# Edge weights of a graph layer emptied from PSUM one tile at a time instead of two

## The edit

VectorE empties the weights of a group in four operations of one tile (128 x 256) each, one behind the addition of each of the four tiles, in place of two operations of two tiles (128 x 512) behind the second and third addition. The semaphore s_wev counts four per group, so its two waiters wait for other numbers: SyncE for the store of a group and TensorE ahead of the next weights in the same banks.

```diff
             def store(i, u, last):
...
-                    sp.wait_ge(s_wev, g_ * 2 + 2)
+                    sp.wait_ge(s_wev, g_ * 4 + 4)
...
-            def evacuate(i, g_, k, h):
-
-                if h == 0:
+            def evacuate(i, g_, k, at):
+
+                if at == 0:
                     dve.wait_ge(s_wt, g_ + 1)
                     if not (isinstance(i, int) and i == 0):
                         dve.wait_ge(s_wd[k], i * 16)
-                src = bank[(2 if k % 2 == 0 else 6) + h][:, :].rearrange("p (t b f) -> p t b f", t=2, b=2)
-                by = rec[:, bass.ds(g_ * GM + h, 3), :][:, 0:3:2, R_SH:R_ONE + 1:R_ONE - R_SH]
-                v.tensor_tensor(wout[:, k, h:h + 3:2, :].rearrange("p t (b f) -> p t b f", b=2), src,
-                                bcast(by.unsqueeze(3), [P, 2, 2, 2 * MUL]), ALU.mult).then_inc(s_wev, 1)
+                h, pair = at % 2, at // 2
+                src = bank[(2 if k % 2 == 0 else 6) + h][:, pair * 4 * MUL:(pair + 1) * 4 * MUL]
+                by = rec[:, bass.ds(g_ * GM + pair * 2 + h, 1), :][:, 0, R_SH:R_ONE + 1:R_ONE - R_SH]
+                v.tensor_tensor(wout[:, k, pair * 2 + h, :].rearrange("p (b f) -> p b f", b=2),
+                                src.rearrange("p (b f) -> p b f", b=2),
+                                bcast(by.unsqueeze(2), [P, 2, 2 * MUL]), ALU.mult).then_inc(s_wev, 1)
...
                 add(i, u)
-                if at == 1:
-                    evacuate(i, g_, k, 0)
-                if at == 2:
-                    evacuate(i, g_, k, 1)
+                evacuate(i, g_, k, at)
...
             def weights(g_, k, pair):
                 if pair == 0:
-                    wait(pe, s_wev, g_ * 2 - 2)
+                    wait(pe, s_wev, g_ * 4 - 4)
```

## The computation

```python
# first graph layer
XF = jnp.matmul(x, filters)
msgs = edge_weight[:, None] * XF[edge_col]
out = jax.ops.segment_sum(msgs, edge_row, num_segments=N_NODES)
...
# second graph layer: the weights of the edges
h = jax.nn.silu(edge_attr @ fc_w1 * (1.0 / np.sqrt(float(NUM_BASIS))))
h = jax.nn.silu(h @ fc_w2 * (1.0 / np.sqrt(64.0)))
w = h @ fc_w3 * (1.0 / np.sqrt(64.0))
wA, wB, wC, wD = jnp.split(w, 4, axis=1)
...
m0a = wA * es * sh0
```

## The kernel as it stood

| | before |
|---|---|
| median of 3 runs | 3161.34 us |
| profiled execution | 3159.8 us |
| span of its profile | 3158.1 us |
| granted TensorE clock, mean | 0.814 |
| TensorE matmul busy | 2015.4 us (64%) |
| VectorE busy | 1794.6 us (57%) |
| ScalarE busy | 990.2 us (31%) |
| GpSimd busy | 1494.0 us (47%) |
| evacuations of the weights (L733) | 159.4 us in 232 operations |
| additions (L741) | 134.4 us in 464 operations |
| gathers of this stage (L583) | 441.0 us in 464 issues |

### Profiler output for the unedited kernel

One profiled execution on the slowest core, in us unless ns is written; L12 is line 12 of the kernel. 1 busy time (PEld: TensorE's weight loads), 2 busy tenths in 40 slices (PEclk: granted clock), 3 DMA queues, 4 the chain that ended last, 5 costly groups with the idle time before them and its releaser, 6 DMA issues. The chain is left out here.

```text
span 3158.1 us, 56147 instructions
## 1 busy us (share of the span) xinstructions
PE 2015.4 (64%) x15416; PEld 1440.0 (46%) x15416; DVE 1794.6 (57%) x3852; ACT 990.2 (31%) x3085; POOL 1494.0 (47%) x1511
## 2 busy tenths in 40 slices
PE   5440000078887888797688679966666565647997
PEld 1330000044444444665543368855555555635664
DVE  7620000045555545476489968878888887575332
ACT  1000000044444444232243300036555555412332
POOL 0877777766777666000000000057777777002554
PEclk8555555577899777788899889989999999858999
DMA  3100000065566557200001155456666667242333
GB/s 144 46 6 6 6 7 6 6 210 192 192 203 201 192 188 173 52 0 18 24 27 35 37 113 112 104 196 200 198 199 198 198 198 179 29 152 78 58 58 46
DMA packets 168999, 338.53 MB, mean 107 GB/s; under 512 B 41032, under 2 KB 103739, under 8 KB 168376
## 3 DMA queue, kind: packets, MB, share of 16 engines
q1 hardware_dynamic: 100280, 197.37, 19.5%
q0 software_dynamic: 68608, 139.81, 18.4%
HBM read 244.09 MB, written 92.96 MB: 107 GB/s over the span
## 5 line engine op out<-in xcount | busy, mean ns | idle before, releaser
L583 POOL DMA_INDIRECT e_g<-y_rows,dst_all x464 | 473.0, 1019 | 655.8 <-POOLq L1400 512.3
L583 POOL DMA_INDIRECT g<-z_rows,dst_all x464 | 441.0, 951 | 185.7 <-issue 131.4
L339 POOL DMA_INDIRECT rec_sorted<-rec_in,row x416 | 422.7, 1016 | 200.8 <-issue 130.7
L2004 ACT ACTIVATE e_ohs<-e_oh,rec 128x64 f32<-128x64 f32 x1392 | 359.3, 335 | 273.6 <-PE bank L2079 155.5
L2073 PE MATMUL bank<-e_prod,e_oh 128*64 128x128 f32 x928 | 196.2, 294 | 257.5 <-DVE e_prod L2035 234.2
L741 DVE TENSOR_TENSOR acc<-acc,bank 128x129 f32 x464 | 134.4, 290 | 295.5 <-PE bank L804 217.1
L765 PE MATMUL bank<-ident,e_attr 128*128 128x128 f32 x29 | 11.1, 383 | 443.0 <-ACT e_attr L655 443.0
L804 PE MATMUL bank<-g,oh 128*64 128x129 f32 x1856 | 231.5, 338 | 94.3 <-DVE acc L741 73.3
L714 DVE MEMSET acc<- 128x6579 f32 x1 | 5.5, 5541 | 435.2 <-issue 435.2
L2035 DVE TENSOR_TENSOR e_prod<-e_w,e_g 128x384 f32<-128x384 f32 x464 | 236.7, 551 | 0.0
L2046 DVE TENSOR_TENSOR acc<-acc,bank 128x256 f32 x464 | 193.2, 416 | 61.3 <-DVE acc L2046 58.1
(11 more groups left out here) (429 smaller groups left out, 5069.9 us busy)
## 6 DMA issues: line engine op xcount, KB each, us to landing
w_rows<-e_wout SPq DMA_DIRECT2D x116, 512.0 KB, 3.4
e_w<-w_rows SPq DMA_DIRECT2D x116, 512.0 KB
mx_shf<-q_rows SPq DMA_DIRECT2D x192, 125.0 KB, 3.2
ex_w<-in_L_ffn_W SPq DMA_DIRECT2D x16, 512.0 KB, 10.2
g<-z_rows,dst_all POOLq DMA_INDIRECT x464
e_g<-y_rows,dst_all POOLq DMA_INDIRECT x464
rec_sorted<-rec_in,row POOLq DMA_INDIRECT x416, 2.1
z_rows<-z SPq DMA_DIRECT2D x2, 3125.0 KB
```

The costliest lines, as they stand in the source:

```text
L339: nc.gpsimd.indirect_dma_start(out=c.rec_dram, out_offset=bass.IndirectOffsetOnAxis(ap=row[0:n, t:t + 1], axis=0), in_=rec_in[0:n, t, :], ...
L583: nc.gpsimd.indirect_dma_start(out=slots[j % UN], out_offset=None, in_=table, in_offset=bass.IndirectOffsetOnAxis(ap=c.dst_all[:, j:j + 1] ...
L2004: r = nc.scalar.activation(ohs[:, u % 4, d, :], oh[:, u % (2 * OG), :], ACT.Copy, scale=flat(rec, j)[:, R_SH + 1 + d:R_SH + 2 + d])
```

## Measured

New time over old: 1.015, so slower.

The changed kernel took 3200.1 us, median of 4 runs (3198.4 to 3202.0). The kernel before took 3151.9 us in the 4 runs that are set beside it (3138.0 to 3169.3). The ratio is 1.015, with a 95% interval of 1.009 to 1.021: the change made the kernel slower by about 48 us. The profiled execution took 3202.0 us, its span is 3200.3 us, and its mean granted clock is 0.819 against 0.814, so TensorE was granted no less than before. Over the 43 further runs of the kernel before that were made beside the experiments, the time goes with that clock: the 17 runs at 0.811 or less have a median of 3175.9 us, the 11 runs at 0.819 to 0.825 one of 3156.0 us. The four runs of the changed kernel stood at 0.819 to 0.825 as well, so at the same clock it is slower by 44 us, 1.4%.

A forecast was written before the change was run, and what follows sets the result against it. The prediction took GpSimd's gathers and TensorE running behind at a low clock to share the first edge stage's limit. Of GpSimd's 46.9 us of waits about 12 us would come back, giving 3,150 us, range 3,118 to 3,182.

The forecast's parts named there:

- the gathers' own pace: First edge stage: GpSimd's 0.950 us busy and 0.28 us of issue make 1.23 us a tile; the stretch took 1.32 us.
- its slack: TensorE's extra waits in the instruction order, for weights two groups ahead: they were to keep two tiles of slack.
- The step that failed first: First edge stage: additions stand behind 0.687 us evacuations, costing TensorE 51.8 us in 400 us; with four, behind about 0.42 us.
- The second step: First edge stage: VectorE's extra 0.31 us a group, 36 us over 116 groups, falls mostly into 182 us idle per 400 us.
- the step that GpSimd sets the pace at a high clock whatever VectorE does: First edge stage: where the granted clock is high, GpSimd's gathers set the pace; at 0.98 TensorE was 78% busy.
- The rival: First edge stage: VectorE's fixed costs near 1.23 us a tile, stage grows some 4%, to 3,185 us; over 1% slower: 0.07.
- The 12 us that were to come back: First edge stage: a quarter to a third of GpSimd's 46.9 us of waiting for TensorE was to be saved.

## Afterwards

### Why the prediction was wrong

The measured outcome is slower by 1.5% (interval 0.9 to 2.1%), some 48 us, to 3200.1 us, where 3,150 us, at most 3,182, and "within 1%" were forecast.

**The main cause.** VectorE's queue is the part of the engine that takes its instructions one by one: it hands operations to the data path and does register work, register loads and waits by itself. In the first edge stage it sets the pace, and the change made it longer in two ways. The four evacuations of a group of four tiles need four pieces of register work for their addresses, not two, which adds 0.31 us to the 4.51 us that the queue needs for a group when nothing holds it up, some 33 us over the 108 groups where the addresses come from registers. And they move the store of the weights and the loads of the bucket numbers (one ahead of each addition) against each other, so that what the loads take beyond 0.30 us grows from 54 to 67 us. Both were shown by taking them away from the changed kernel: with fixed addresses in the evacuations it took 0.992 of the time before, with only the store held back by two evacuations 1.005, and without the loads of the bucket numbers 0.988, while the four evacuations stayed in all three. With the four evacuations in the two old places the time was 1.007, and the stage's gathers took 19.3 us more than before, where the changed kernel's took 32.4 us more. So the number of operations makes half to two thirds of the loss and the place the rest. The stage's gathers account for 32 of the 42 us between the two profiles.

**What held.** GpSimd does wait for TensorE in this stage, TensorE does wait for additions, and the gathers' own pace is the floor, 1.25 us a tile where 1.23 was forecast: without the loads the gathers took 581.1 us for 464. The evacuation of one tile costs 0.419 us, 0.42 was forecast. The changed wait of TensorE for evacuations kept its slack: in 400 us its weight loads for the last layer of the small network stood idle for 31 us before and after. The granted clock does not make the loss: it was 0.814 in the profile before and 0.819 after, and at the same clock the changed kernel is 44 us slower.

**The step that failed first** was that TensorE waits for additions because these stand behind evacuations of 0.687 us, and would wait less when none stands behind more than 0.42 us. The waits grew, from 73.3 to 104.1 us over the stage. The gap between an evacuation's end and the next addition (0.30 us in the trace before, marked "issue": nothing in the profile ended it) was there to be read: the load of the bucket number and the register work behind it keep the addition back beyond the evacuation's end, so a shorter evacuation lets the addition start no earlier than that queue does.

**The second step** was that VectorE had 182 us idle before its additions in 400 us, so that more work would be "mostly off the path". That is the data path's idle time. The queue's own time is not in the busy figure at all; only part of the idle time was free. Of the idle time before additions in 400 us, what nothing in the profile ended grew from 43.7 to 90.8 us. With it fell the step that GpSimd sets the pace at a high clock whatever VectorE does: from 800 to 900 us the changed kernel had a clock of 0.86 and issued 70 gathers, the kernel before had 0.80 and issued 74. The forecast priced the extra work at 0.31 us per group from the data times (4 x 0.421 less 2 x 0.687 us), which by chance is also what the register work came to (with fixed addresses and the same data times the loss was gone), and then set it aside.

**The rival was the better forecast.** It said that the fixed cost per operation, register work and the load of each bucket number bring VectorE near the pace of the gathers, that the stage grows by some 4%, 25 us, and the time to 3,185 us; over 1% slower was given 7%. Its direction and mechanism held. Its size was short, 32.4 us more in the gathers, and it did not have the collision of the loads with the store: nothing in it asked what a store issued one tile later would meet. With the four evacuations in the old places, where the loads' excess was nearly that of before, the gathers took 19.3 us more.

**The 12 us that were to come back**, a quarter to a third of GpSimd's 46.9 us of waiting for TensorE, did not; the waiting became 84.7 us.

**What stays open.** In the profile the second edge stage, not touched by the change, had gathers from 2109.6 to 2730.6 us, 621.0 us, against 615.5 us before, and what followed took some 3 us more. In the profiles of the six further kernels, all with the same code there, these gathers took 615.5 to 622.1 us, so the 5.5 us are within what this stage varies by from one execution to the next; nothing shows that the change made them. Nor is it shown why a load that begins within 0.5 to 1.75 us behind the store's issue is slow; in the median the store's packets were under way from 0.9 to 2.8 us behind it, and loads that began 2 us behind it took 0.30 us among the last of them. The Trainium skill, "Perfetto Trace Analysis", section "DMA Instruction — HWDGE (DVE, Sync)", says that the block that generates descriptors is shared by the sequencers of VectorE and SyncE. That would be a candidate; no run here tests whether a register load goes through it.

### What to carry to other kernels

An engine's busy share leaves out its queue. Where an operation has idle time before it that is marked "issue", read the queue's records between two operations and add them up: register loads, register work and waits are a chain of their own, and splitting an operation in two lengthened it here by 0.155 us. In this stage fixed addresses, or fewer and larger operations where the addresses come from registers, were worth more than a shorter stay in front of the next operation; where the queue doesn't bound a stage, they need not be. And moving a store in time is a change of its own: see which loads on another engine fall beside it.

### What the runs showed of the hardware

- A register load from SBUF on VectorE takes 0.30 us when undisturbed (297 ns the shortest) and up to 1.20 us when it begins shortly behind the issue of a 512 KB store on SyncE; 0.75 to 1.0 us behind it, 73 loads took 1.00 us on average.
- From one addition to the next, with the load of a bucket number and nothing else between them, VectorE's queue needs 0.99 us, of which the data path is busy 0.29 us. An operation with one address from a register adds 0.152 to 0.158 us, 0.080 to 0.086 us of it register work.
- An operation of one element per partition on VectorE shows 160 ns in the profile.
